# Top-k attention: new fixed orders on TensorE and ScalarE, partial products evicted by VectorE, second lane sums one period later

### What does this kernel compute?

```python
scores = jnp.einsum('bhqd,bhkd->bhqk', q, k) * D ** (-0.5)
topk_vals, topk_idx = jax.lax.top_k(scores, k_top)        # k_top = int(0.7 * 1024)
sparse = jnp.full_like(scores, NEG_FILL).at[bi, hi, ti, topk_idx].set(topk_vals)
attn = jax.nn.softmax(sparse, axis=-1)
ctx = jnp.einsum('bhqk,bhkd->bhqd', attn, v)
```

### What does the change do?

TensorE's and ScalarE's orders become new fixed lists. On TensorE the first `masked_t` of a period stands ahead of the scores, the scores are taken one tile at a time between the other work, and the lane sums of the second half follow one period later. On ScalarE the counts are cut 6 and 2, with one tile of `exps` after each piece, and the distances are cut 3, 3 and 2. The evictions of the partial products (`products_out`) move from ScalarE to VectorE, one at the start of a period and one ahead of the drops. VectorE's order is redrawn around them, and the third trial point comes one tile earlier.

```diff
--- before.py
+++ after.py
@@ -340,6 +340,12 @@
         within = lambda n: 0 <= n < GROUPS
 
 
+        SCORES, MASKED, WITH_V, SUMS = range(4)
+        PE_PLAN = ((MASKED, 0), (SUMS, 1), (SCORES, 0), (SCORES, 1), (MASKED, 1), (WITH_V, 0), (MASKED, 2), (WITH_V, 1), (MASKED, 3),
+                   (WITH_V, 2), (MASKED, 4), (WITH_V, 3), (SCORES, 2), (SCORES, 3), (SUMS, 0), (MASKED, 5), (WITH_V, 4),
+                   (SCORES, 4), (MASKED, 6), (WITH_V, 5), (SCORES, 5), (SCORES, 6), (MASKED, 7), (WITH_V, 6),
+                   (SCORES, 7), (WITH_V, 7))
+
         def scores(pe, n, tiles):
             if tiles[0] == 0:
                 pe.wait_ge(s_qk[n % SLOTS], 32 * SPLIT * SPLIT * (n // SLOTS + 1))
@@ -389,26 +395,15 @@
             mm.then_inc(s_pt, 1)
 
         def pe_period(pe, n):
-            if within(n + 2):
-                scores(pe, n + 2, (0, 1))
-            for j in range(QT):
-                if within(n - 1):
+            for what, j in PE_PLAN:
+                if what == SCORES and within(n + 2):
+                    scores(pe, n + 2, (j,))
+                elif what == MASKED and within(n - 1):
                     masked_t(pe, n - 1, j)
-                    if j > 0:
-                        pv(pe, n - 1, j - 1)
-                    if j == QT - 1:
-                        lane_sums(pe, n - 1, 0)
-                if within(n + 2):
-                    if j == QT - 2:
-                        scores(pe, n + 2, (2, 3))
-                    elif j == QT - 1:
-                        scores(pe, n + 2, (4,))
-            if within(n - 1):
-                pv(pe, n - 1, QT - 1)
-            if within(n + 2):
-                scores(pe, n + 2, (5, 6, 7))
-            if within(n - 1):
-                lane_sums(pe, n - 1, 1)
+                elif what == WITH_V and within(n - 1):
+                    pv(pe, n - 1, j)
+                elif what == SUMS and within(n - 1 - j):
+                    lane_sums(pe, n - 1 - j, j)
 
 
         def count(act, n, k, tiles):
@@ -442,17 +437,12 @@
                 nc.scalar.activation(ET[:, j % 2, 4 * h:4 * h + 4, :], ps[:, BANK * (4 + h):BANK * (5 + h)], ACT.Exp,
                                      scale=EXP_SCALE).then_inc(s_ex, 1)
 
-        def products_out(act, n, half):
-            act.wait_ge(s_pv, QT * n + 4 * half + 4)
-            nc.scalar.activation(part[:, half, :], ps[:, BANK * (6 + half):BANK * (7 + half)],
-                                 ACT.Identity).then_inc(s_po, 1)
-
-        ONE, TWO, THREE, DIST, EXP, OUT = range(6)
-        PLAN = ((ONE, 4), (EXP, 1), (ONE, 4), (EXP, 2), (TWO, 4), (EXP, 1), (TWO, 4), (EXP, 2), (OUT, 1), (THREE, 8),
-                (EXP, 2), (DIST, 8), (OUT, 1))
+        ONE, TWO, THREE, DIST, EXP = range(5)
+        PLAN = ((ONE, 6), (EXP, 1), (ONE, 2), (EXP, 1), (TWO, 6), (EXP, 1), (TWO, 2), (EXP, 1), (THREE, 6),
+                (EXP, 1), (THREE, 2), (EXP, 1), (DIST, 3), (EXP, 1), (DIST, 3), (EXP, 1), (DIST, 2))
 
         def act_period(act, n):
-            done = [0] * 6
+            done = [0] * 5
             for what, m in PLAN:
                 tiles = tuple(range(done[what], done[what] + m))
                 done[what] += m
@@ -463,8 +453,6 @@
                 elif what == EXP and within(n - 1):
                     for j in tiles:
                         exps(act, n - 1, j)
-                elif what == OUT and within(n - 1):
-                    products_out(act, n - 1, tiles[0])
 
 
         def evacuate(dve, n, j):
@@ -527,17 +515,16 @@
             st.did(V.tensor_scalar(flip[:, g, :], below[:, n, :], 31, FLIP_MAGNITUDE, ALU.logical_shift_left, ALU.bitwise_xor))
             st.wait()
 
-        def nearest(dve, n, pairs):
+        def near(dve, n, j):
             g = n % 2
-            for p in pairs:
-                for j in (2 * p, 2 * p + 1):
-                    if j >= 2:
-                        dve.wait_ge(s_t8, QT * n + j - 1)
-                    V.tensor_scalar(Y[:, j % 2, :], S[:, g, j, :].bitcast(I32), flip[:, g, j:j + 1], None,
-                                    ALU.bitwise_xor).then_inc(s_y, 1)
-                for j in (2 * p, 2 * p + 1):
-                    dve.wait_ge(s_y, QT * n + j + 1)
-                    V.max(top8[:, n, j, :], Y[:, j % 2, :].bitcast(F32)).then_inc(s_t8, 1)
+            if j >= 2:
+                dve.wait_ge(s_t8, QT * n + j - 1)
+            V.tensor_scalar(Y[:, j % 2, :], S[:, g, j, :].bitcast(I32), flip[:, g, j:j + 1], None,
+                            ALU.bitwise_xor).then_inc(s_y, 1)
+
+        def nearest(dve, n, j):
+            dve.wait_ge(s_y, QT * n + j + 1)
+            V.max(top8[:, n, j, :], Y[:, j % 2, :].bitcast(F32)).then_inc(s_t8, 1)
 
         def select(dve, st, n):
             g = n % 2
@@ -559,6 +546,10 @@
             V.tensor_scalar(drop[:, j, :], S[:, g, j, :], cut[:, g, j:j + 1].bitcast(F32), mx[:, n, j:j + 1],
                             ALU.is_lt, ALU.add).then_inc(s_mk, 1)
 
+        def products_out(dve, n, half):
+            dve.wait_ge(s_pv, QT * n + 4 * half + 4)
+            V.tensor_copy(part[:, half, :], ps[:, BANK * (6 + half):BANK * (7 + half)]).then_inc(s_po, 1)
+
         def products(dve, n, half):
             b, h = n // HEADS, n % HEADS
             dve.wait_ge(s_pt, 2 * n + half + 1)
@@ -568,26 +559,39 @@
             V.tensor_copy(den[:, tiles, h], out[:, :, HD]).then_inc(s_cx[half], 1)
 
         def dve_period(dve, st, n):
+            if within(n - 2):
+                products_out(dve, n - 2, 1)
             if within(n):
                 exact_count(dve, n)
+                sides(dve, st, n)
+                near(dve, n, 0)
+            if within(n - 2):
+                products(dve, n - 2, 1)
             if within(n + 1):
                 point(dve, st, n + 1, 1)
-            if within(n - 2):
-                products(dve, n - 2, 1)
             if within(n):
-                sides(dve, st, n)
-                nearest(dve, n, range(0, 3))
+                near(dve, n, 1)
+                for p in range(3):
+                    nearest(dve, n, 2 * p)
+                    nearest(dve, n, 2 * p + 1)
+                    near(dve, n, 2 * p + 2)
+                    if p < 2:
+                        near(dve, n, 2 * p + 3)
             if within(n + 1):
                 point(dve, st, n + 1, 2)
             if within(n):
-                nearest(dve, n, range(3, 4))
+                near(dve, n, 7)
+                nearest(dve, n, 6)
+                nearest(dve, n, 7)
                 select(dve, st, n)
+            if within(n - 1):
+                products_out(dve, n - 1, 0)
             for j in range(QT + 1):
                 if within(n) and j < QT:
                     dropped(dve, n, j)
                 if within(n + 2) and j > 0:
                     evacuate(dve, n + 2, j - 1)
-                if j == 4 and within(n + 1):
+                if j == 3 and within(n + 1):
                     point(dve, st, n + 1, 3)
             if within(n - 1):
                 if n == GROUPS:
@@ -676,7 +680,7 @@
 
             @block.tensor
             def _(pe):
-                for n in range(-2, GROUPS + 1):
+                for n in range(-2, GROUPS + 2):
                     pe_period(pe, n)
 
             @block.scalar
```

### Where does the old version spend its time?

How to read it: one execution, slowest core, us unless ns; L and a number is a source line. 1 busy time by engine, 2 the same in 40 slices (tenths; PEclk the granted TensorE clock), 3 DMA queues, 4 the chain that set the end, 5 groups by cost and what they waited for, 6 DMA issues and landing times. The chain is left out here.

```text
span 4348.3 us, 104860 instructions
## 1 busy us (share of the span) xinstructions
PE 3014.0 (69%) x40290; PEld 1948.8 (45%) x40291; DVE 3527.8 (81%) x5516; ACT 2537.3 (58%) x4151; POOL 1191.0 (27%) x598
## 2 busy tenths in 40 slices
PE   5466666666666665777767777777777777777777
PEld 2244444444444444454444544454444444444544
DVE  5888888888888887888688868886888588858885
ACT  4888898988888885344434443444444444434443
POOL 0000000000000001554355425552545254525441
PEclk7555555555555556788888897888888888888888
DMA  0000000000000001221122112221212121212121
GB/s 23 4 6 6 7 6 7 8 7 6 6 6 6 8 5 39 50 46 42 45 50 48 42 44 48 48 48 44 48 43 48 45 49 42 48 46 48 43 46 56
DMA packets 92719, 138.24 MB, mean 32 GB/s; under 512 B 32672, under 2 KB 34976, under 8 KB 91168
## 3 DMA queue, kind: packets, MB, share of 16 engines
q1 hardware_dynamic: 92448, 134.54, 13.0%
HBM read 23.27 MB, written 1.05 MB: 6 GB/s over the span
## 5 line engine op out<-in xcount | busy, mean ns | idle before, releaser
L364 PE MATMUL ps<-q_stack,k_stack 72*128 72x128 bf16 x2048 | 430.7, 298 | 300.1 <-ACT exps_t_a L442 286.7
L427 ACT ACTIVATE junk_act<-scores,points 128x1024 bf16<-128x1024 f32 x512 | 580.2, 1140 | 6.0 <-DVE points L504 6.0
L1177 PE MATMUL ps<-w_qkv,x_tile 128*128 128x512 f32 x384 | 270.2, 801 | 427.3 <-ACT ctx_bt L1351 427.3
L1117 POOL TENSOR_TENSOR qk_cos<-qk_normed,rotary_scaled 128x1024 f32<-128x1024 f32 x96 | 226.4, 2359 | 1031.0 <-DVE qk_normed L1488 1031.0
L364 PEld LDWEIGHTS ps<-q_stack,k_stack 72*128 72x128 bf16 x2048 | 282.1, 139 | 401.2 <-issue 400.7
L653 POOL COPY v_head<-v_a 128x64 f32<-128x64 f32 x32 | 7.5, 236 | 1628.0 <-PE ps L379 1599.4
L1170 PE MATMUL ps<-w_qkv,x_tile 128*128 128x512 f32 x768 | 405.9, 659 | 65.8 <-DVE qk_normed L1488 33.6
L366 PE MATMUL ps<-minus_ident,drops 128*128 128x128 bf16 x2048 | 438.3, 301 | 0.0
L351 PE MATMUL ps<-k_stack,q_stack 72*128 72x512 bf16 x512 | 249.6, 614 | 264.7 <-DVE scores L474 185.8
L1375 ACT ACTIVATE exps_b<-sims 128x1024 f32<-128x1024 f32 x96 | 101.4, 1056 | 528.2 <-DVE sims L1520 528.2
L442 ACT ACTIVATE exps_t_a<-ps 128x512 f32<-128x512 f32 x512 | 287.9, 589 | 175.1 <-PE ps L366 175.0
(11 more groups left out here) (199 smaller groups left out, 7233.3 us busy)
## 6 DMA issues: line engine op xcount, KB each, us to landing
v_windows<-v_tok SPq DMA_DIRECT2D x1536, 64.0 KB
w_qkv<-b_wqkv SPq DMA_DIRECT2D x7, 1536.0 KB, 6.7
q_stack<-q_parts SPq DMA_DIRECT2D x288, 16.0 KB
k_stack<-k_parts SPq DMA_DIRECT2D x288, 16.0 KB
w_o<-b_wo SPq DMA_DIRECT2D x7, 512.0 KB, 3.6
w<-b_w SPq DMA_DIRECT2D x7, 341.0 KB, 3.0
w<-b_w SPq DMA_DIRECT2D x7, 192.0 KB, 2.9
x<-x_t SPq DMA_DIRECT2D x1, 1024.0 KB, 4.8
```

The costliest lines, as they stand in the source:

```text
L364: nc.tensor.matmul(out, ks[:, n % SLOTS, P * c:P * (c + 1)], qs[:, n % SLOTS, P * j:P * (j + 1)], start=True, stop=False)
L427: nc.scalar.activation(junk_a[:, j % 2, :], S[:, g, j, :], ACT.Sign, bias=at, accum_out=cnt[:, g, k, j:j + 1]).then_inc(s_ct, 1)
L1177: nc.tensor.matmul(ring(i), xst[:, p1, :], w_qkv[:, QK + BANK * i:QK + BANK * (i + 1)], start=True, stop=True).then_inc(s_v, 1)
```

### How long did it take before?

| | before |
|---|---|
| median of 3 runs | 4345.6 us (4343.69 to 4352.09) |
| the profiled execution | 4350.0 us, span 4348.3 us |
| from 800 to 1200 us (attention): VectorE busy | 340.68 of 400 us |
| ScalarE busy | 356.04 of 400 us |
| TensorE busy, granted clock | 261.44 of 400 us, 0.56 of full speed |
| ScalarE waiting for `masked_t` there | 43.8 us in 63 waits |
| VectorE waiting for counts, for scores | 33.3 us, 20.3 us |
| one half of `exps`, one `products_out` there, mean | 589 ns, 583 ns |

### What was expected?

The prediction took a loop over the operand slots through all engines to bound the attention: its stretches summed to 51.8 us against 50.4, about 1.3 us more over 32 periods, 42 us, giving 4385 us, between 4305 and 4420.

### Did it help?

Change in run time: +0.21%.

The changed kernel takes 4356.37 us (median of 20 runs, 4345.46 to 4422.75), the kernel before 4346.51 us (20 runs, 4341.50 to 4353.40): ratio 1.0021, 95% interval 1.0013 to 1.0029. That is some 10 us slower; 4385 us were predicted. One run of the changed kernel, that of 4422.75 us, was at a granted clock of 0.68 against 0.738 to 0.748 in the other 19, and is left out of the ratio.

A forecast was written before the change was run, and what follows sets the result against it.

The forecast's parts named there:

- The loop that was to cost 42 us: Attention, loop over the operand slots through all engines: 51.8 us against 50.4, about 1.3 us more in each of 32 periods.
- "slower": Sign of the forecast for the changed kernel's time: slower 0.61, the same 0.11, faster 0.28.
- last masked tile to the scores of its slot (transfers): First stretch of the loop: transfers into the freed operand slot take 13.5 us before the scores can start.
- these scores, a masked tile, its exponentials: Second stretch: scores 0 and 1 take 1.9 us, masked tile 1 1.8 us; with its exponentials the loop stands at 17.9 us.
- ScalarE, up to VectorE's second trial point: Third stretch, 10.1 us: eight second counts of 1.14 us, with a tile of exponentials among them, end at 28 us.
- second trial point to score 3 (VectorE): Fourth stretch, 10.9 us: VectorE runs to the end of the second evacuation, so score 3 starts at about 38.9 us.
- TensorE's dense run: Last stretch, from score 3: scores, a lane sum, masked tiles and products with V take 12.9 us, closing the loop at 51.8.
- The way to the other side: TensorE's dense run gets the full clock for part of 12.9 us: period about 48.8 us, time about 4295 us; faster 0.28.
- VectorE loses one flip of a tile and gains an eviction: VectorE from the second trial point to the end of the second evacuation: 10.8 us before, with this exchange in the change.

### Why was the prediction wrong in size, and right in direction by luck?

**The kernel is some 10 us slower because of the end of the attention, which the forecast left out.** The end takes 12.0 us longer (59.15 against 47.15 us), since engines whose own work has run out wait there for evictions that now stand in VectorE's list. The loop that was to cost 42 us costs about 2 us in all. So "slower" came true for another reason than the one given.

**The loop was the right one, and its sum was 1.2 us too long.** The operands of a group lie in one of four slots, and the transfers into a slot can start only behind the last masked tile of the group four before. I forecast that this closes a loop of 51.8 us through all engines against 50.4 us before, and 42 us of loss over 32 periods. Measured, the loop takes 50.60 us on average against 50.54 us (the last 24 turns of each trace), and 28 periods, counted by GpSimd's refills of V, took 50.60 against 50.52 us each: about 2 us of loss in all. Traces of two kernels with the same steady periods, in which only evictions of the last two groups were moved, have 50.46 and 50.66 us, so this difference is not clear of zero. By stretches:

| stretch of the loop, us | forecast | changed kernel, mean | kernel before, mean |
|---|---|---|---|
| last masked tile to the scores of its slot (transfers) | 13.5 | 13.58 | 13.55 |
| these scores, a masked tile, its exponentials | 4.4 | 4.23 | 4.23 |
| ScalarE, up to VectorE's second trial point | 10.1 | 10.04 | 17.65 |
| second trial point to score 3 (VectorE) | 10.9 | 10.66 | 10.73 |
| score 3 to the end of the last masked tile (TensorE) | 12.9 | 12.08 | 4.38 |
| sum | 51.8 | 50.60 | 50.54 |

The change takes 7.6 us of ScalarE's work out of the loop (four counts, and two tiles of exponentials with their waits) and puts 7.7 us of TensorE's work into it: this is why so large a redrawing moves the period by nothing. That the transfers set it is shown in both kernels: with a fifth slot for the k operands, which takes nine of the 18 transfers off the loop, the changed kernel took 4282.0 us and the kernel before 4281.2, against 4347.1 without, at 48.1 and 48.2 us a period.

**The step that failed in the sum** is TensorE's dense run, the work from score 3 to the last masked tile with hardly a gap: forecast at 12.9 us, measured 12.49 us at half the clock and 12.08 us on average. I had added durations of single rows, in which a matmul that begins before the last one ended counts its overlap twice. In one turn at half the clock the four scores, forecast at 3.7 us, took 3.33 us to the next start, and the lane sums, forecast at 1.8 us, took 1.56; the masked tiles and the products with V came out 0.1 us longer than forecast. The other stretches make the remaining 0.4 us, 0.24 of it the one from the second trial point: the row it was read from belongs to the one turn of 28 in which it was 0.23 us longer than in the others. Against a difference of 1.3 us between two loops of 50 us, 0.8 and 0.4 us are nearly all.

**The way to the other side happened in part.** I named a granted full clock for part of the dense run, at 48.8 us a period. In five of 24 turns the clock rose on the way, and the run took 10.4 to 11.2 us; four of these turns took 48.7 us, the price named. In 19 it stayed at half. The page "TensorE: Matmul & The Clock Gate" of the Trainium skill (What's actually happening) says that the array runs at half clock by default and that activity releases it; the trace agrees that both levels occur, 0.50 throughout one such run and 0.63 on average in another of the same 100 matmuls, but the first was not released though TensorE was busy for 12.47 of its 12.50 us.

**The measured loss is in the end.** From the last refill of V to the normalisation the attention took 59.15 us, against 47.15 us; up to that refill the two profiles differ by 1.35 us. The sum, periods times a loop, had no term for it. In the last periods ScalarE and TensorE have no counts and no new scores and run ahead, but their next step needs an eviction of partial products, and this now stands in VectorE's list behind the search, the drops and finally the marks of the last group: TensorE waited 14.56 us for one whose products had been ready since 1682.1 us. The page "PSUM — Partial Sum Buffer" of the Trainium skill (Engine vs sequencer instructions) calls the queues of VectorE and ScalarE strictly first in, first out; the trace agrees, the eviction ran only at 1695.90 us, right behind the selection. With the evictions of the last two groups alone back on ScalarE, four of 64, the kernel took 4350.3 us against 4351.8 (ratio 0.9995, 0.9983 to 1.0006), and this end 49.5 us. Moving only the first of these evictions ahead gained nothing (ratio 1.0026), as TensorE then waited at the next. This is the main cause of the measured 10 us, and it is shown.

**That VectorE loses one flip of a tile and gains an eviction was right, but not weighed.** The forecast said this of VectorE's stretch from the second trial point to the end of the second evacuation. I took it as unchanged, about 10.8 us, and did not say that the evictions on VectorE cost what the orders gain. With both on ScalarE and all new orders kept the kernel took 4319.5 us against 4347.1 (ratio 0.9935, 0.9915 to 0.9954); that stretch fell by 0.60 us, and the dense run to 11.37 us, with the clock up on the way in 14 of 24 turns. With the first half's alone on ScalarE it took 4326.3 us against 4351.8 (0.9934). So, by the medians, the orders gain some 28 us and the evictions on VectorE lose some 37. In the two traces, whose spans lie 46 us apart, 33 us of this are in 28 periods (27 us with the eviction ahead of the drops alone on ScalarE) and 14 us at the end. Why the clock rose more often in these kernels was not tried.

### What carries over to other kernels?

Close the loop before adding up savings: where the reuse of a buffer leads through a transfer and all engines in order, work taken off one engine counts only if the new order puts no other work into the loop. Then look at the last periods by themselves, where engines whose own work has run out wait for small items placed on an engine that is still busy. When a trial takes away one of several waits in a row and the time stays, read its trace before dropping the theory.

### What did the runs show of the hardware that was not expected?

TensorE can be at half clock with hardly a gap in its work: it was busy 12.47 of 12.50 us in one run of masked tiles, products with V, scores and lane sums, at a granted clock of 0.50 throughout. And where 0.6 us of VectorE's work ahead of this run was moved to ScalarE, the clock rose on the way more often: in 14 of 24 turns with both evictions there and in 10 with the first half's alone, against 5 in the changed kernel and 4 and 7 in two more traces with its steady periods. The mean of TensorE's run fell from 12.08 to 11.37 and 11.74 us by this, in the first case by more than the work that was moved; it is one trace of each kernel, and the cause stays open.
